# A two-layer graph network with expert mixtures: GpSimd forms the product of state and update gate, in a new order of its sends

### Which function is being tuned?

```python
A = (adj != 0).astype(x.dtype)
h = x                                     # layer-normalised
for i in range(3):
    m = einsum('bnd,de->bne', h, weight[i])
    aggr = einsum('bst,bsd->btd', A, m)
    i_r, i_z, i_n = split(aggr @ w_ih.T + b_ih, 3)
    h_r, h_z, h_n = split(h @ w_hh.T + b_hh, 3)
    r, z = sigmoid(i_r + h_r), sigmoid(i_z + h_z)
    n = tanh(i_n + r * h_n)
    h = (1.0 - z) * n + z * h
```

### Which lines change?

VectorE's `layer` no longer multiplies the state by z; it waits for `r_kept` instead. GpSimd does it in `keep`, six times a step, into the same tile. Its other work of the step stands between these products: sends in runs of four, and the scales.

```diff
--- before.py
+++ after.py
@@ -301,6 +301,7 @@
         for k in range(2):
             tiles[k]["out"] = [sem(f"t{k}_out{j}") for j in range(4)]
         t_in = [sem(f"t_in{j}") for j in range(8)]
+        r_kept = sem("r_kept")
         r_combined, r_yTp, r_h0, r_adj, r_mp, r_m, r_aggp, r_agg, r_rz, r_np, r_sig, r_t, r_n, r_backp = (
             sem(f"r_{n}") for n in ("combined", "yTp", "h0", "adj", "mp", "m", "aggp", "agg", "rz", "np", "sig", "t",
                                     "n", "backp"))
@@ -769,17 +770,40 @@
                     pool.wait_ge(n_rstd, G.g + 1)
                     pool.tensor_tensor(shift[:, :], less_mean[:, :], rstd[:, :], ALU.mult).then_inc(n_shift, 1)
 
-                if C:
-                    scale(C[0])
-                if L:
-                    send_all(L[1], 1)
-                if C:
-                    scale(C[1])
-                if N:
-                    scale_n(N[0])
-                    scale_n(N[1])
-                if C:
-                    send_all(C[0], 1)
+                def keep(G, l):
+                    n = turn(G, l)
+                    pool.wait_ge(r_sig, 2 * n)
+                    if C and l == 0:
+                        pool.wait_ge(r_backp, C[G.b].g + 1)
+                    if l:
+                        pool.wait_ge(r_h[G.b], G.u * LAYERS + l)
+                    apart(pool)
+                    pool.tensor_tensor(hT[:, G.b, :], state_in(G, l), gate_z[:, G.b, :], ALU.mult).then_inc(r_kept, 1)
+
+                for l in range(LAYERS):
+                    for b in range(2):
+                        if R:
+                            keep(R[b], l)
+                        if C and l == 0 and b == 0:
+                            scale(C[0])
+                        if L and l == 0 and b == 1:
+                            weights(L[1], 1)
+                            number(L[1], 1)
+                            send(L[1], 1, 0)
+                        if L and l == 1 and b == 0:
+                            send(L[1], 1, 1)
+                        if C and l == 1 and b == 0:
+                            scale(C[1])
+                        if N and l == 1 and b == 1:
+                            scale_n(N[0])
+                        if C and l == 2 and b == 0:
+                            weights(C[0], 1)
+                            number(C[0], 1)
+                            send(C[0], 1, 0)
+                        if C and l == 2 and b == 1:
+                            send(C[0], 1, 1)
+                        if N and l == 2 and b == 1:
+                            scale_n(N[1])
 
             recurrence_steps(pool, recurrence)
             mixture(1)
@@ -1862,15 +1886,14 @@
             def layer(G, l):
                 n = turn(G, l)
                 state, c, z = hT[:, G.b, :], cand[:, G.b, :], gate_z[:, G.b, :]
-                ch = Chain(dve, r_chain2, 3, n - 1)
+                ch = Chain(dve, r_chain2, 2, n - 1)
                 dve.wait_ge(r_sig, 2 * n - 1)
                 ch.step(dve.scalar_tensor_tensor(c, small[:, :], gru_b[:, 1, 2:3], gate_r[:, G.b, :], ALU.add,
                                                  ALU.mult))
                 dve.wait_ge(r_np, n)
                 dve.tensor_tensor(c, c, ring[:, 2, :], ALU.add).then_inc(r_t, 1)
 
-                dve.wait_ge(r_sig, 2 * n)
-                ch.step(dve.tensor_tensor(state, state_in(G, l), z, ALU.mult))
+                dve.wait_ge(r_kept, n)
                 dve.wait_ge(r_n, n)
                 ch.step(dve.scalar_tensor_tensor(c, z, 1.0, c, ALU.subtract, ALU.mult))
                 ch.end()
```

### What does the profiler show before the change?

The page is one execution under the profiler, slowest core; times in us unless marked ns, Lnnn a source line. Parts: engine busy times, 40 slices in busy tenths (PEclk is TensorE's granted clock), DMA queues, the critical chain, the costliest instruction groups (busy, mean ns, idle before and its releaser), DMA issues.

```text
span 1554.1 us, 38764 instructions
## 1 busy us (share of the span) xinstructions
PE 1302.8 (84%) x9478; PEld 1041.0 (67%) x9479; DVE 994.4 (64%) x3339; ACT 784.8 (51%) x1853; POOL 738.5 (48%) x914
## 2 busy tenths in 40 slices
PE   4999999999988889993999999999950799999920
PEld 1677777777767889993566555555630799999920
DVE  3467787878776757774478778777754344444445
ACT  2566766666654334441466555655530455555510
POOL 3116566565666676663003445435445345454420
PEclk9999999999997999997899999999985899999965
DMA  5501111111012233335001111010001222222246
GB/s 138 171 15 50 36 45 33 46 34 34 22 41 58 80 106 99 95 90 172 28 19 37 49 35 54 29 41 28 22 25 45 57 67 69 65 69 65 67 140 201
DMA packets 117583, 100.02 MB, mean 64 GB/s; under 512 B 16736, under 2 KB 106368, under 8 KB 117504
## 3 DMA queue, kind: packets, MB, share of 16 engines
q1 hardware_dynamic: 86288, 49.20, 11.4%
q0 software_dynamic: 17568, 37.31, 7.2%
q10 hardware_dynamic: 13648, 12.58, 2.6%
HBM read 55.95 MB, written 43.09 MB: 64 GB/s over the span
## 4 chain that ended last, share of the span: by engine, by line
PE 36%; POOL 7%; issue 7%; DVE 6%; DMA 5%; ACT 2%; DVEq 1%; SPq 0%; POOLq 0%; ACTq 0%
PE heads L1035 9%; PE ring L1024 9%; POOL rows L697 5%; PE small L1024 3%; DMA wide<-pairs 3%; DMA pairs<-wide,x_tile 2%; PE heads L1083 2%; PE tp L1014 2%; PE small L1092 2%; PE ring L1097 2%; PE ring L1098 1%; PE ring L1099 1%; DVE xs L1836 1%; POOL pairs L740 1%; PE heads L1069 1%
## 5 line engine op out<-in xcount | busy, mean ns | idle before, releaser
L740 POOL DMA_INDIRECT pairs<-wide,x_tile x280 | 276.7, 988 | 221.0 <-DVE wide L1817 137.7
L697 POOL DMA_INDIRECT rows<-yg,slot_u x256 | 256.0, 1000 | 103.3 <-issue 64.6
L1024 PE MATMUL ring<-wide 128*128 128x128 f32 x1680 | 235.2, 284 | 4.9 <-DVE wide L1792 3.6
L1035 PE MATMUL heads<-w_sb,wide 128*128 x1664 | 233.0, 276 | 0.4 <-DVE wide L1815 0.4
L1024 PEld LDWEIGHTS ring<-wide 128*128 128x128 f32 x1680 | 209.5, 196 | 13.3 <-issue 6.0
L1792 DVE COPY wide<-w_sb 128x512 f32 x280 | 121.9, 435 | 138.6 <-PE ring L1024 66.9
L1035 PEld LDWEIGHTS heads<-w_sb,wide 128*128 128x128 f32 x1664 | 209.9, 193 | 0.7 <-issue 0.6
L1331 ACT ACTIVATE wide<-ring,c_cols 128x128 f32<-128x128 f32 x408 | 116.4, 369 | 89.1 <-PE ring L1024 87.1
L873 PE MATMUL heads<-values_all,wide 128*128 128x128 f32 x1024 | 142.7, 283 | 0.1
L873 PEld LDWEIGHTS heads<-values_all,wide 128*128 128x128 f32 x1024 | 125.4, 193 | 0.3 <-issue 0.3
L836 PE MATMUL ring<-sel,s_parts 80*128 80x128 bf16 x1024 | 122.7, 219 | 0.0
(11 more groups left out here) (262 smaller groups left out, 2795.1 us busy)
## 6 DMA issues: line engine op xcount, KB each, us to landing
x_tile<-rows SPq DMA_DIRECT2D x280, 66.0 KB
wide<-pairs SPq DMA_DIRECT2D x16, 512.0 KB, 4.0
wide<-pairs ACTq DMA_DIRECT2D x16, 512.0 KB, 4.5
pairs<-wide,x_tile POOLq DMA_INDIRECT x280
xs<-in_x_dram SPq DMA_DIRECT2D x16, 256.0 KB, 3.0
adj_in<-in_adj_dram SPq DMA_DIRECT2D x16, 256.0 KB, 3.3
w_sb<-in_L_ffn_w_dram SPq DMA_DIRECT2D x2, 2048.0 KB, 13.2
rows<-yg,slot_u POOLq DMA_INDIRECT x256, 2.3
```

Source lines behind the costliest of these rows:

```text
L697: pool.indirect_dma_start(rows[layer], bass.IndirectOffsetOnAxis(ap=slot_u[:, G.b, q, k:k + 1], axis=0), yg[:, G.b, q, k, :], None).then_i ...
L740: pool.indirect_dma_start(results[k], bass.IndirectOffsetOnAxis(ap=x_tile[:, a.m, D:D + 1].bitcast(U32), axis=0), y_tiles[k][:, a.m % Y_BU ...
L1024: ins = pe.matmul(bank[:, c * P:(c + 1) * P], w_nows[k][:, a.m % W_BUFS[k], c * P:(c + 1) * P], xT_tile[:, a.m % 4, :], start=True, stop=True)
L1035: ins = pe.matmul(bank, hidTs[k][:, a.m % 4, c * P:(c + 1) * P], w_out[:, bass.ds(e, 1), c, :], start=(c == 0), stop=(c == C - 1))
```

### How long did it take before?

| | us |
|---|---|
| median of 3 runs | 1559.17 |
| lowest, highest | 1553.41, 1559.66 |
| the profiled execution's own time | 1555.91 |
| its span | 1554.1 |
| TensorE busy | 1302.8 (84%) |
| VectorE busy | 994.4 (64%) |
| ScalarE busy | 784.8 (51%) |
| GpSimd busy | 738.5 (48%) |

### Did it help?

Change in run time: +4.7%.

The changed kernel takes 1631.74 us (median of 4 runs, 1627.86 to 1632.98) against 1558.72 us for the kernel before in the same comparison: a ratio of 1.0472, 95% interval 1.0442 to 1.0501, or 73 us more.

A forecast was written before the change was run, and what follows sets the result against it. The prediction took the recurrence's chain TensorE, ScalarE, VectorE to be held up by GpSimd's in-order queue: 1559 + 60 (seams with low clock) + 8 (mid-step) = 1627 us, said as 1622 for possible overlap; range 1592 to 1648 us, 8 chances in 10.

The forecast's parts named there:

- The wait at the seam: Seam between two steps: ScalarE waits 8.0 us for N's second-group scale, behind both runs of four sends, in six steps.
- The low clock: TensorE behind the seam's wait: it comes back at a low clock, about 2 us more in each of six steps.
- The mid-step: C's second scale in mid-step: the product between the send runs adds about 1.3 us to ScalarE's 4.07 us wait, six times.
- the product which VectorE gets 5 us late: Product held up by the first run of sends: 5 us late, but mostly inside the wait that was there.
- The gain on VectorE: Recurrence chain: taking away VectorE's 0.68 us product shortens it by little, since the next VectorE operation waits for ScalarE's tanh.
- The rival of the prediction: VectorE limits the steps, GpSimd's queue has room: up to 33 us goes, 1526 us; faster by over 0.5% had chance 0.05.
- The step that missed: Final sum: 1627 us lowered to 1622 us because some of it may overlap.

### Why was the prediction right?

**The main cause.** The kernel became 73 us slower (1558.7 to 1631.7 us) because the new order on GpSimd puts the normalisation scale of the next pair's second group behind eight sends and a product. ScalarE needs this scale at the seam between two steps and executes in order, so it waits 8.2 to 8.6 us at each of six seams, 50.7 us in all, and TensorE behind it. With only this scale moved behind the eight sends in the kernel before, and no product on GpSimd, the time was 1610.2 us against 1557.2 us without the move: 53 of the 73 us. With the scale put ahead of the second run of four sends in the changed kernel it was 1599.4 us, 32 us less than the changed kernel. The other 20 us go to the product's place in the queue by the traces: it makes the wait 1.3 us longer at each seam (8.5 against 7.2 us in the run without it) and the wait in mid-step 1.7 us longer, 18 us in six steps. No run isolates this part.

**The wait at the seam: said 8.0 us, was 8.5.** The prediction added up GpSimd's queue from the moment when the row numbers for the sends are known: 1.2 us of numbering and first issue, four sends at 1.25, a product of 1.3, four sends, a scale of 1.3, 13.8 us to the shift, which is the scale's result. The trace has 14.1 us, and ScalarE starts 0.24 us after the shift. The product was priced from a broadcast product of the same size at 1.27 us and took 1.27 us.

**The low clock: said about 2 us, was 2.1.** Behind a wait of 8.6 us TensorE's granted clock was 0.50 for the first 3.5 us and 1.00 from 917 us on, and two matmuls of 128 x 512 took 1.91 and then 1.02 us; these are the levels of 1.2 and 2.4 GHz. Over six seams the first sigmoid behind the wait came 1.8 to 2.6 us later than in the kernel before, 2.1 us in the mean. The estimate came from a shorter wait of 3.55 us elsewhere in the step, and fitted, because the cost was hardly less behind a shorter wait at the seam: with TensorE's wait cut to 3.4 us the first four matmuls still took 1.11 us, against 0.66 us in the kernel before, and the mean cost was 2.0 us. The Trainium skill, "TensorE: Matmul & The Clock Gate", section "HAM oscillation — how this bites in real kernels", describes a kernel that waits in every tile and so starts each burst of matmuls at the half clock; the trace agrees, with one such restart at the seam and one in mid-step.

**The mid-step: said 1.3 us more, was about 1.7.** In the middle layer ScalarE waits for another scale, that of the second of the two groups that left the recurrence one step before. This wait grew from 4.1 us to between 5.1 and 6.5 us. The prediction had only the scale in mind. In four of six steps the wait ended with the landing of the last send from the buffer that ScalarE was to write, not with the scale: once at 946.94 us, where the scale's result was there at 945.58. The product between the two runs of four delays both. The prediction also said that the product which VectorE gets 5 us late here would mostly hide in the wait that was already there. That held: VectorE waits 5.1 to 5.4 us for it, and the step grew in this place by 1.7 us only.

**The gain on VectorE: said little, was at most 5 us.** With the product left out altogether, formed by no engine, the kernel took 1552.5 us against 1557.2 us. The product ran while ScalarE formed the tanh; of 33 us of work removed, 25 came back as waiting for the tanh. The rival of the prediction, 33 us faster, had VectorE as the limit, and the run shows that it isn't.

**The step that missed.** The terms came to 1627 us (8.0, 2 and 1.3 us in each of six steps), and the prediction took 5 us off because some of it might overlap, without a row for that. The trace shows no such saving: every term was a little larger than said, the three add up to 12.3 us for a step, and the step grew by 12.5 us, 75 us for six. The forecast of 1622 us was 10 us low, within its range.

**What the repair showed.** Putting the scale back ahead of the sends does not mend it. With the scale first in the changed kernel, the product stood behind the first four sends, VectorE waited 8.0 to 8.4 us for it, and the kernel took 1637.7 us, the slowest of all. Eight sends are about 10 us of GpSimd's queue, and two short results are wanted within 2 us of each other while they run: the product for the new state and the scale. Whichever of the two stood behind sends made an engine wait. In the kernel before there was one such result only, and it stood ahead of the sends. What remains untried is an order in which both stand ahead of all eight sends and the second run of four goes into the step after.

### What carries over to other kernels?

Before a short operation moves to an engine that has slack by its busy share (48% here), write down that engine's queue at the moment when the result is wanted, with start times: slack as a mean says nothing of a queue that never overtakes. Moving work off an engine brings its length only where that engine's result, and not another's, ends the next wait; leaving the operation out is a cheap run that bounds the gain (about 5 us here) before the rest is designed. And look at what else the new order moves: 53 of the 73 us came with a scale that the change's purpose did not touch.

### What did the runs show of the hardware?

- At these seams the cost of TensorE's return from a wait hardly depended on the length of the wait: after 3.2 to 3.5, 7.4 to 7.5 or 8.4 to 8.8 us idle, six seams each in three kernels, the first four matmuls of 128 x 128 took 1.11 to 1.12 us each time, against 0.66 us without a wait. Shortening ScalarE's wait from 8.5 to 3.3 us therefore won little more than the wait. It is no fixed rule: in the kernel before, six mid-step waits of TensorE lasted 3.46 to 3.60 us, and behind one of them (3.46 us, at 1133.85 us) the clock stayed at 1.00 and eight matmuls took 1.16 us, where they took 2.07 to 2.08 us behind the other five.
- A small operation of VectorE was held up beside a product on GpSimd. With the scale put first in the changed kernel, a bf16 addition of 128 x 8 with two inputs took 1.85 to 1.95 us at each of six seams, where its median is 0.17 us, and ended within 0.1 us of the end of the product beside it; the group's busy time grew by about 10 us. The float32 operations of 128 x 512 kept their mean of 0.69 us, but they mostly wait for the product and run behind it, so this tells little of them. The Trainium skill, "SBUF — State Buffer", section "Summary: rules for kernel authors", says that when a VectorE operation has two SBUF inputs and the GpSimd operation reads SBUF, the one that issues second is blocked until the first has finished. The trace agrees with that only in part: VectorE's operation ends with the product of 1.27 us, but its record begins 0.5 to 0.7 us before the product's, and no run here separates the port from other reasons. In the changed kernel itself the same operations had 0.16 us each, so this is no part of its 73 us.
